# Gates of a windowed attention: stationary weights in four column tiles, exponential from PSUM, turned by VectorE

### What does this kernel compute?

```python
xn = rms_norm(x, gamma, dim)
q, k, v = split(xn @ W_qkv)                      # 16 heads of 64
out = sliding_window_attention(q, k, v, 32)      # softmax over this block of 32 keys and the one before
gates = xn @ W_gates + b_gates                   # W_gates is 128 x 16
out = out * sigmoid(gates)[..., None]            # one gate for each token and head
return out.reshape(b, S, 1024) @ W_out
```

### What was edited?

The gates' weights become the stationary operand, padded from 16 to 32 columns with zeros, in each of four column tiles; tile j takes the j-th block of 32 tokens of each 128, so that partition 32j + h holds head h of those tokens. ScalarE takes the exponential straight from PSUM with the negated bias per partition, and VectorE turns each 32x32 block, so that tokens are on partitions again. In the loop the exponential moves ahead of the copy of z to float16 and frees the bank; the turn comes in quad 3. GpSimd's difference waits for the split of z in place of the gates' sum. The bias comes in by eight transfers, one for each 16 partitions.

```diff
-        gate_bias = sb("gate_bias", [128, HEADS])
-        wg = sb("wg", [128, HEADS])
+        gate_bias = sb("gate_bias", [128, 1])
+        wg = sb("wg", [128, 32])
...
-        gate = [sb(f"gate{i}", [128, TILES, HEADS]) for i in range(2)]
+        gate = [sb(f"gate{i}", [128, TILES, 32]) for i in range(2)]
+        gate_rows = sb("gate_rows", [128, TILES, 32])
...
             def gates(bank, gg):
                 pe.wait_ge(s_zT, gg + 1)
                 take(bank)
-                for i in range(TILES):
-                    tokens = zT[gg % 2][:, WINDOW + 128 * i:WINDOW + 128 * i + 128]
-                    op = mm(ps[:, bank, 16 * i:16 * i + 16], tokens, wg[:, :], start=True, stop=True)
+                blocks = zT[gg % 2][:, WINDOW:].rearrange("c (n j q) -> c n j q", j=4, q=32)
+                for j in range(4):
+                    op = mm(ps[32 * j:32 * j + 32, bank, 0:128], wg[:, :], blocks[:, :, j, :], start=True, stop=True)
                 op.then_inc(s_gp, 1)
-                holder[bank] = (s_g, gg + 1)
+                holder[bank] = (s_gexp, gg + 1)
...
-            act.dma_start(wg[:, :], w_gates).then_inc(s_wgates, 16)
-            act.dma_start(gate_bias[:, :], b_gates.rearrange("(a h) -> a h", a=1).to_broadcast([128, HEADS])
-                          ).then_inc(s_wgates, 16)
+            act.dma_start(wg[:, 0:HEADS], w_gates).then_inc(s_wgates, 16)
+            for i in range(8):
+                act.dma_start(gate_bias[HEADS * i:HEADS * i + HEADS, :], b_gates.rearrange("(h a) -> h a", a=1)
+                              ).then_inc(s_wgates, 16)
...
-            def gate_exp(gg):
-                act.wait_ge(s_g, gg + 1)
-                act.activation(gate[gg % 2][:, :, :], gate[gg % 2][:, :, :], ACT.Exp, scale=-1.0).then_inc(s_gexp, 1)
+            def gate_exp(bank, gg):
+                act.wait_ge(s_gp, gg + 1)
+                if gg == 0:
+                    act.wait_ge(s_wg, 1)
+                else:
+                    act.wait_ge(s_g, gg)
+                act.activation(gate_rows[:, :, :], ps[:, bank, 0:128].rearrange("p (n q) -> p n q", q=32), ACT.Exp,
+                               scale=-1.0, bias=gate_bias[:, 0:1]).then_inc(s_gexp, 1)
...
                     if q == 2 and group(s + 2):
+                        gate_exp(WORK_BANK[2, "G"], g + 2)
                         act.wait_ge(s_zk, 48 * (g + 2))
                         act.activation(z_parts[:, :, 0, :], z[:, :, :], ACT.Copy).then_inc(s_zhi, 1)
-                        gate_exp(g + 2)
...
-            def gate_sum(bank, gg):
-                dve.wait_ge(s_gp, gg + 1)
-                dve.tensor_tensor(gate[gg % 2][:, :, :], ps[:, bank, 0:64].rearrange("p (a h) -> p a h", h=HEADS),
-                                  gate_bias[:, :].unsqueeze(1).to_broadcast([128, TILES, HEADS]),
-                                  ALU.add).then_inc(s_g, 1)
+            def gate_turn(gg):
+                dve.wait_ge(s_gexp, gg + 1)
+                dve.transpose(gate[gg % 2][:, :, :].rearrange("p n h -> p (n h)"),
+                              gate_rows[:, :, :].rearrange("p n q -> p (n q)")).then_inc(s_g, 1)
...
                     if q == 3:
-                        dve.wait_ge(s_gexp, g + 2)
+                        dve.wait_ge(s_g, g + 2)
...
                     if q == 3 and group(s + 2):
                         z_low(g + 2)
+                        gate_turn(g + 2)
...
                     if q == 2 and group(s + 2):
                         z_split(g + 2)
-                        gate_sum(WORK_BANK[2, "G"], g + 2)
...
-                        pool.wait_ge(s_g, g + 3)
+                        pool.wait_ge(s_zsplit, g + 3)
                     difference(0, g + 3)
```

More of the change, by code:

```diff
@@ L719, in prologue @@
                         folded_vo_out(1, (0, 1))
-                        gate_exp(0)
+                        gate_exp(7, 0)
                         act.activation(wk_hi[:, :], ffn_wT[:, 1, :], ACT.Copy).then_inc(s_wkhi, 1)
@@ L725, in prologue @@
                         turned(7, 0, 2)
-                gate_exp(1)
+                gate_exp(6, 1)
             def slot(g, s, quads):
@@ L809, in _ @@
                 dve.memset(yT[i][:, :, 0:1], 0.0)
+            dve.memset(wg[:, HEADS:], 0.0)
             dve.memset(mean_var[:, :, :], 1.0).then_inc(s_pad, 1)
@@ L1022, in prologue @@
                 dve.wait_ge(s_gam, 16)
-                dve.wait_ge(s_wgates, 32)
-                dve.tensor_scalar(wg[:, :], wg[:, :], gam[:, 0:1], None, ALU.mult).then_inc(s_wg, 1)
+                dve.wait_ge(s_wgates, 16 * 9)
+                dve.tensor_scalar(gate_bias[:, :], gate_bias[:, :], -1.0, None, ALU.mult)
+                dve.tensor_scalar(wg[:, 0:HEADS], wg[:, 0:HEADS], gam[:, 0:1], None, ALU.mult).then_inc(s_wg, 1)
                 z_low(0)
@@ L1027, in prologue @@
                 add(1)
-                gate_sum(7, 0)
                 dve.wait_ge(s_x[0], 2)
@@ L1046, in prologue @@
                 z_split(1)
-                gate_sum(6, 1)
+                gate_turn(0)
                 dve.wait_ge(s_wkhi, 1)
@@ L1114, in sums @@
                     yield from link(dve.tensor_tensor(den[:, :], d_half[:, 0:HEADS], d_half[:, HEADS:], ALU.add))
-                    yield from link(dve.scalar_tensor_tensor(den[:, :], gate[own][:, nq, :], 1.0, den[:, :], ALU.add,
+                    yield from link(dve.scalar_tensor_tensor(den[:, :], gate[own][:, nq, 0:HEADS], 1.0, den[:, :], ALU.add,
                                                              ALU.mult))
```

### What did one profiled run look like?

The page is one execution under the profiler, slowest core; times in us unless marked ns, Lnnn a source line. Parts: engine busy times, 40 slices in busy tenths (PEclk is TensorE's granted clock), DMA queues, the critical chain, the costliest instruction groups (busy, mean ns, idle before and its releaser), DMA issues.

```text
span 856.5 us, 17507 instructions
## 1 busy us (share of the span) xinstructions
PE 819.9 (96%) x6586; PEld 597.5 (70%) x6586; DVE 727.1 (85%) x2174; ACT 634.3 (74%) x1261; POOL 131.8 (15%) x118
## 2 busy tenths in 40 slices
PE   5789999999999999999999999999999999999876
PEld 4656777677767767777777777777777777766555
DVE  5679888888889888888988888898888888878894
ACT  4557868697786869778786977878697787766652
POOL 0000110211212131111213121121212112010100
PEclk9799999999999999999999999999999999999998
DMA  8200000000000000000000000000000000000000
GB/s 266 79 25 1 8 18 1 26 13 26 13 24 2 13 26 13 25 14 26 1 13 26 13 25 14 25 2 13 26 13 25 14 25 2 13 24 14 1 13 26
DMA packets 19188, 20.31 MB, mean 24 GB/s; under 512 B 1952, under 2 KB 13216, under 8 KB 19104
## 3 DMA queue, kind: packets, MB, share of 16 engines
q1 hardware_dynamic: 18384, 19.17, 7.1%
q10 hardware_dynamic: 720, 0.02, 0.0%
HBM read 6.86 MB, written 4.19 MB: 13 GB/s over the span
## 4 chain that ended last, share of the span: by engine, by line
PE 86%; DVE 9%; ACT 3%; issue 1%; DMA 0%; DVEq 0%; ACTq 0%
PE ps L364 24%; PE ps L531 13%; PE ps L381 7%; PE ps L286 6%; PE ps L309 6%; PE ps L311 6%; PE ps L310 6%; PE ps L555 3%; PE ps L386 3%; PE ps L357 3%; PE ps L261 2%; PE ps L303 2%; PE ps L276 1%; ACT t L606 1%; DVE m_half L1091 1%
## 5 line engine op out<-in xcount | busy, mean ns | idle before, releaser
L364 PEld LDWEIGHTS ps<-fold_vo,U 128*128 128x128 f32 x2048 | 238.2, 192 | 4.0 <-ACT U L647 1.6
L364 PE MATMUL ps<-fold_vo,U 128*128 128x128 f32 x2048 | 240.6, 276 | 0.2 <-ACT U L647 0.2
L642 ACT ACTIVATE P_hi<-P 128x512 f16<-128x512 f32 x128 | 78.5, 631 | 127.3 <-DVE P L882 125.9
L606 ACT ACTIVATE t<-ps 128x512 f32<-128x512 f32 x256 | 139.6, 606 | 9.3 <-PE ps L311 4.8
L647 ACT ACTIVATE U<-ps 128x512 f32<-128x512 f32 x256 | 132.3, 616 | 15.5 <-PE ps L386 15.5
L1091 DVE TRANSPOSE_TENSOR_REDUCE m_half<-ps 128x16 f32<-128x512 f32 x128 | 89.3, 709 | 46.6 <-PE ps L531 39.0
L531 PE MATMUL ps<-t,zT 128*32 128x512 f32 x1024 | 123.1, 598 | 0.6 <-ACT ps L734 0.6
L309 PE MATMUL ps<-zT_hi,fold_qk_lo 128*128 128x512 f32 x256 | 101.5, 397 | 1.3 <-ACT fold_vo L627 1.3
L311 PE MATMUL ps<-zT_hi,fold_qk_hi 128*128 128x512 f32 x256 | 100.7, 393 | 0.0
L310 PE MATMUL ps<-zT_lo,fold_qk_hi 128*128 128x512 f32 x256 | 100.4, 392 | 0.0
L886 DVE TENSOR_TENSOR P_lo<-P,P_hi 128x1024 f16<-128x1024 f32 x64 | 78.0, 1218 | 23.7 <-ACT P_hi L642 23.7
(11 more groups left out here) (130 smaller groups left out, 1274.4 us busy)
## 6 DMA issues: line engine op xcount, KB each, us to landing
z_own<-z_parts SPq DMA_DIRECT2D x16, 256.0 KB, 2.3
out_dram<-x SPq DMA_DIRECT2D x15, 256.0 KB, 2.3
z_prev<-z_parts SPq DMA_DIRECT2D x16, 192.0 KB, 2.6
t<-in_L_attn_W_qkv_dram SPq DMA_DIRECT2D x3, 512.0 KB, 6.3
z_prev<-z_parts SPq DMA_DIRECT2D x16, 48.0 KB, 2.1
x<-in_L_attn_x_dram SPq DMA_DIRECT2D x2, 256.0 KB, 3.6
t<-in_L_attn_W_out_dram SPq DMA_DIRECT2D x1, 512.0 KB, 8.5
cst<-in_constants_dram SPq DMA_DIRECT2D x1, 280.0 KB, 6.5
```

Of the source, the lines that this page charges most:

```text
L364: op = mm(ps[:, bank, 0:128], U[:, h, :, :].rearrange("p b q -> p (b q)"), fold_vo[:, h, :], start=(h == 0), stop=(h == HEADS - 1))
L606: act.activation(t[gg % 2][:, h, :], ps[:, bank, :], ACT.Copy).then_inc(s_tev, 1)
L642: act.activation(P_hi[:, i, :], P[quad % 2][:, i, :], ACT.Copy).then_inc(s_phi, 1)
```

### How long did it take before?

| | |
|---|---|
| median of 3 runs | 859.39 us (855.17 to 860.10) |
| the profiled execution's own time | 858.37 us |
| its span in the profile | 856.5 us |
| busy: TensorE (PE) | 819.9 us, 96% |
| busy: weight loads (PEld) | 597.5 us, 70% |
| busy: VectorE (DVE) | 727.1 us, 85% |
| busy: ScalarE (ACT) | 634.3 us, 74% |
| chain that ended last | PE 86%, DVE 9%, ACT 3% |
| of that, gates (line 303) | 2% |

### Faster or slower?

The kernel needs nearly the same time, 0.49% less.

| | before | after |
|---|---|---|
| median, 20 runs each | 858.74 us | 854.45 us |
| lowest and highest | 855.17, 860.10 | 850.87, 857.06 |
| the profiled execution's own time | 858.37 us | 855.58 us |
| its span | 856.5 us | 853.8 us |
| busy PE / PEld | 819.9 / 597.5 us | 816.3 / 585.7 us |

The ratio is 0.9951, 95% interval 0.9937 to 0.9965: 4.3 us (0.5%) faster, little more than half of the 7.9 us forecast.

The account below looks back on a forecast made before the run. The prediction took TensorE as the bound: about 0.5 us saved in each of 14 loop groups, 7 us, plus perhaps 0.9 us in the prologue, 7.9 us off 859.4, gives 851.5 us, between 847.5 and 857.0.

Parts of the forecast that it names:

- The gates' new cost: Gates on TensorE: eight records in column tiles take 0.3 us with start-up instead of 0.99 us, saving 0.7 us per group.
- The scores' wait for the masks: Scores behind the gates: they need ScalarE's masks, so they can't move up by much more than 0.5 us.
- The output and the bank: Output's start: waits for U's eviction plus 0.35 us of exponential, 442.47 against 443.10 us, called some 0.55 us earlier.
- the term of 0.5 us a group: Loop: about 0.5 us saved in each of 14 groups after the waits of scores and output, 7 us in all.
- A longer exponential: ScalarE's exponential, right behind U's eviction and reading the bank: priced at 0.35 us.
- 0.9 us from the prologue: Prologue: perhaps 0.9 us saved from its two groups of gates.
- VectorE's turn in the loop: VectorE's 128x128 turn, replacing an addition: 0.3 us or so, expected to disappear in VectorE's slack.
- The rival of 863 us: Loop: column tiles don't overlap, gates stay near 1 us, turn delays factor 0.3 us 14 times; no separate chance given.

### Why the prediction came out on the right side and too large

Forecast were 7.9 us off, measured were 4.3 us. The main cause: TensorE was the bound, and the gates on its path shrank from 0.99 us to 0.42 us; part of the gain was lost because the output could no longer load its first weights ahead while ScalarE's exponential held their common PSUM bank. From the gates' start to that of the shift, behind the output, it went from 6.70 to 6.38 us in a turn in mid-kernel. By the timeline the gain was 0.29 to 0.33 us in thirteen of the 14 groups of the loop and 0.53 us in the last, 4.5 us together, against 4.3 us measured in all.

- **The gates' new cost.** Forecast were 0.3 us for the eight records in column tiles in place of 0.99 us. They take 0.42 us by the record, and 0.36 us on the chain of the kernel in which VectorE frees the bank and the masks come early, where nothing else holds them. This term was right within 0.12 us. "TensorEngine Tiling (Array Packing)" of the Trainium skill, section "When to Use Tiling", lists this very move: swap stationary and streaming operand when the right side has few columns, then tile by columns; the trace agrees, as the gates went from 0.99 to 0.36 us on the chain.
- **The scores' wait for the masks.** It was said that the scores can't move up by much more than 0.5 us, as ScalarE's masks, which they need, then end last. They moved up by 0.52 us. Right; and with the masks put earlier as the only edit the time was 853.7 us against 854.5, and gates to shift stayed at 6.38 us, since the next wait was already there.
- **The output and the bank: the step that failed.** The prediction put the output's start at the end of U's eviction plus 0.35 us of exponential, "again some 0.55 us" earlier. By its own rows (442.47 against 443.10 us) that is 0.63 us; why 0.55 was put down isn't said. The output's piece of the chain did move by that, from 3.38 us behind the gates' first record before to 2.83 us after; that it met 0.55 so closely is in part luck. But the sum counted a start and left out what has to come ahead of it. Before, the first weight load lay beneath the factor's matmul; with the bank free only at 441.42 us, it lies bare, and the output takes 3.79 in place of 3.57 us. So the term of 0.5 us a group was 0.32 us. With the bank freed by a VectorE copy instead, gates to shift fell to 6.17 us and the time to 852.5 us; with the exponential put 0.52 us later, still from PSUM, it rose from 6.38 to 6.90 us and the time to 862.1 us; with VectorE's release and early masks together it fell to 6.06 us and the time to 849.4 us, so that 0.64 us a group arrived, about what the gates' own cost fell by.
- **A longer exponential.** It was priced at 0.35 us from the row of 64 columns without a bias; with 128 columns from PSUM and a bias for each partition the median is 0.47 us. It cost less than it looks, as it overlaps the last eviction of U and ends 0.26 us behind it, less than the 0.35 us forecast. The Trainium skill's "ScalarE: Activation LUTs", section "What ACT_TABLE_LOAD costs", gives 280 + 0.833 N ns with such a bias and 186 + 0.833 N without, which makes 387 and 239 ns by its figures, an estimate; the shortest records are near (367 and 256 ns), those in the loop longer.
- **0.9 us from the prologue.** No row was given for it, and it didn't come. The first output started at 72.4 us of the span before and at 73.4 us after. The turn, 0.30 us, stands ahead of the sums there without slack (what follows them starts 0.19 us later), and in that profile TensorE then ran at 1.2 GHz for some 3 us (below). In this term the forecast was wrong in sign for the profiled run; how much of it lies in the median wasn't tried. From the start of the prologue's second gates to the first output it was 21.90 us before and 22.45 us after, but 21.65 us with the masks put early, where the clock stayed up: there 0.25 us was gained.
- **VectorE's turn in the loop.** Forecast at about 0.3 us and without effect. It took 0.30 us, and with 0.28 us more work on VectorE (the copy that frees the bank) the kernel got faster, not slower; with the masks early as well, gates to shift fell by 0.64 us, all that the gates gave up, with the turn still in place.

The rival of 863 us, column tiles that don't overlap, didn't come: eight records were done in 0.42 us.

### What carries over to other kernels?

When a matmul's start hangs on a freed PSUM bank, ask whether the bank is free one weight load earlier than the matmul could start; here it wasn't, and the load came onto the path (3.79 in place of 3.57 us). Price the release against that moment. A shortened stretch on the bounding engine is also cover that other engines lose: list what ran beneath it (here masks, the eviction of U and the exponential) and see which ends last now. When two waits stand one behind the other, taking away the first shows next to nothing until the second is gone as well: early masks alone left gates to shift at 6.38 us, and behind the freed bank they took it from 6.17 to 6.06 us.

### What was unexpected of the hardware?

The bare weight load cost 0.2 us, the length of one load of 128 columns (0.19 us); once per group that took 40% of what the change gained at the scores (0.20 of 0.52 us).

TensorE's granted clock fell at the start of the loop in four of the six profiles, at the end of one wait or 1.1 to 1.4 us behind it. These are the stretches 62 to 66 and 66 to 70 us (us, then busy us and instructions of PE, PEld, DVE, ACT, POOL, the clock, DMA share, GB/s), of the kernel before and then of the kernel after:

```profile
62.00:66.00 4.00, 2.29 (x10) 1.80 (x10) 3.86 (x13) 1.58 (x4) 1.04 (x1) 1.00 0.00 0
66.00:70.00 4.00, 3.48 (x38) 2.42 (x36) 3.76 (x10) 3.58 (x8) 0.00 (x0) 1.00 0.00 0
```

```profile
62.00:66.00 4.00, 2.09 (x6) 1.58 (x6) 3.86 (x13) 1.39 (x3) 1.04 (x1) 0.70 0.00 0
66.00:70.00 4.00, 4.00 (x27) 3.22 (x29) 3.76 (x10) 3.58 (x8) 0.00 (x0) 0.88 0.00 0
```

Ahead of the drop TensorE had been idle for 1.91 us, waiting for the shift's rows; before the change it was 1.71 us, and the clock stayed at 2.4 GHz. While it was at 1.2 GHz two shift matmuls took 1.22 in place of 0.73 us (before, then after):

```profile
63.84 0.73 PE L555 MATMUL ps<-shift_rows,blocks_r 128*128 128x512 f32 x2 [1.71 <-DVE shift_rows L1100]
```

```profile
64.04 1.22 PE L558 MATMUL ps<-shift_rows,blocks_r 128*128 128x512 f32 x2 [1.91 <-DVE shift_rows L1109]
```

From the shift's start to the next factor's it was 8.14 us before and 8.93 us after; with VectorE freeing the bank, with the late exponential, and with VectorE's release and early masks together 9.15 us, with the masks early alone 8.13 us, though the idle time ahead was 1.92 us in each of these four. So the wait alone doesn't decide it, and the cause stays open; some 0.8 to 1.0 us of a single profile can hang on it. The 20 runs of the kernel after show more of it: the five with a mean granted clock of 0.991 took 850.9 to 852.1 us, the six with 0.983 took 855.7 to 857.1 us. So a step of 0.2 us a group is read from a stretch like gates to shift, and not from the total time of one profile.
